# A transformer layer with arccos attention on one core: the first two loop bodies and the order of the key masses

### What does this kernel compute?

```python
q = _l2norm(to_heads(q))
k = _l2norm(to_heads(k))
cos = jnp.einsum('bhsd,bhtd->bhst', q, k)
g_dist = jnp.arccos(jnp.clip(cos, -1.0 + EPS, 1.0 - EPS)) * SPHERE_RADIUS
attn_score = (1.0 + g_dist / BANDWIDTH ** 0.5) ** (-D_INTRINSIC - ALPHA)
n_r = jnp.sum(attn_score, axis=-1)
n_c = jnp.sum(attn_score, axis=-2)
k_tilde = (n_r ** (-A))[..., :, None] * attn_score * (n_c ** (-A))[..., None, :]
probs = k_tilde / jnp.maximum(jnp.sum(k_tilde, axis=-1, keepdims=True), 1e-12)
out = jnp.einsum('bhst,bhtd->bhsd', probs, v)
...
h = h + attn(_layernorm(h)); h = h + ffn(_layernorm(h))
```

### What does the change do?

- In the first body (`it` = -2) the normalisation of the input is done by VectorE, not by GpSimd; the moments of the second group are taken in the same body.
- In the second body (`it` = -1) the scores alternate between banks 0 to 3 and banks 4 to 7, and the value projections come behind the last score. The odd differences are done by VectorE, the even ones by GpSimd. VectorE also does the normalisation, and it does the bias and the square of the projections in place of ScalarE; the two steps that turn the head sums into inverse norms come behind the tanh and arctangent steps on ScalarE.
- In every body with attention output, key masses come one sample at a time, two samples ahead of their use, behind the clips; the scalings of samples 4 to 7 stand between the differences on GpSimd. The copies of the products of samples 2 and 3 go from VectorE to ScalarE. The output's normalisation has one instruction less: the clamp moves into the product. The two bias additions of a pair of values are one instruction.
- In body 0 the bias addition of GpSimd comes behind the first two scalings.

```diff
@@ -823,12 +824,13 @@
 
         POWERS = [(k, step) for k in range(3) for step in ("ln", "exp")]
         POWERS_AT = {2: 3}
-        MASS_AT = {0: 1, 1: 2, 3: 3}
+        MASS_AHEAD = 2
         MOMENTS1_AT = 7
         BACK_AT = 1
         K_AT = {1: (4, 5), 2: (6, 7)}
-        OUT_ON_DVE = {0, 1, 2, 3}
+        OUT_ON_DVE = {0, 1}
         LAST_AT = 3
+        SCALE_AT = {0: (4, 5), 1: (6,), 2: (7,)}
         TURNED_AT = {4: 0, 6: 1, 7: 2, G + 1: 3}
         V_AT = {4: (0,), 5: (1,), 6: (2,), 7: (3,)}
         DOWN_AT = {-1: (0, 1, 2, 3), 1: (4,), 2: (5,)}
...
+        def score_bank(g, s):
+
+            return 4 * (s % 2) if g == 0 else 0
+
+        def values_at(it, s):
+
+            if it < 0:
+                return range(4) if s == G - 1 else ()
+            return V_AT.get(s, ())
...
+            def scale_values(it, s):
+
+                pool.wait_ge(rm_ready, it * G + s + 1)
+                pool.tensor_tensor(vw[0:S, s, :, 0:HD], vw[0:S, s, :, 0:HD],
+                                   vw[0:S, s, :, HD:VD].to_broadcast([S, NH, HD]), ALU.mult).then_inc(vw_ready, 1)
...
             def difference(g, s):
 
                 pool.wait_ge(ln_ready, g * G + s + 1)
-                pool.tensor_tensor(sc[0:S, s, :], lnp[0:S, s % 2, :], sc[0:S, s, :], ALU.subtract).then_inc(x_ready, 1)
+                pool.tensor_tensor(sc[0:S, s, :], lnp[0:S, s % 2, :], sc[0:S, s, :], ALU.subtract
+                                   ).then_inc(x_ready, 1 if g else 2)
...
             def body(it, before, now):
-                out_, score, proj = 0 in now, 1 in now, 2 in now
+                out_, score, proj = 0 in now, 1 in now, 0 in now and 2 in now
+                if out_ and it:
+                    add_bias(it)
                 if out_:
+                    scale_values(it, 0)
+                    scale_values(it, 1)
+                if it == 0:
                     add_bias(it)
-                    scale_values(it, 0)
                 if proj:
                     normalise1(it + 2, range(3))
                 if out_:
-                    scale_values(it, 1)
+                    scale_values(it, 2)
                 if proj:
                     normalise1(it + 2, range(3, NR))
-                if out_:
-                    scale_values(it, 2)
-                if score:
-                    difference(it + 1, 0)
+                if score and not out_:
+                    for s in range(0, G, 2):
+                        difference(it + 1, s)
                 if out_:
                     scale_values(it, 3)
-                if score:
-                    for s in range(1, G - 1):
+                for s in range(G):
+                    if score and out_:
+                        if s == G - 1:
+                            pool.wait_ge(x2_ready, (it + 1) * NR)
                         difference(it + 1, s)
                     if out_:
-                        pool.wait_ge(x2_ready, (it + 1) * NR)
-                    difference(it + 1, G - 1)
+                        for n in SCALE_AT.get(s, ()):
+                            scale_values(it, n)
                 for u in range(4 if 2 in now else 0):
                     q_heads(it + 2, u)
...
+                if s >= 2 and it:
                     act.wait_ge(x_ready, it * G + s - 1)
+                elif s >= 2 and s % 2:
+                    act.wait_ge(first_odd_ready, s // 2)
+                elif s >= 2:
+                    act.wait_ge(x_ready, s)
...
@@ -1061,6 +1081,8 @@
 
                 if step == "tanh":
                     act.wait_ge(x_ready, g * G + 2 * k + 2)
+                    if g == 0:
+                        act.wait_ge(first_odd_ready, k + 1)
...
@@ -1124,13 +1146,16 @@
                     logs(it + 1, n)
                 if 0 in now and 2 not in now:
                     rstd(rstd2, mv2, mv2_ready, it, rstd2_ready, rstd_order(it, 2))
-                for u in range(8 if 2 in now else 0):
+                late_norms = 1 in now and 0 not in now
+                for u in range(8 if 2 in now and not late_norms else 0):
                     qk_raw(it + 2, u)
                     if u == 1 and 0 in now:
                         rstd(rstd2, mv2, mv2_ready, it, rstd2_ready, rstd_order(it, 2))
                     if u == 4:
                         qk_norm(it + 2, 0)
-                if 2 in now:
+                    if u == 5 and now == {2}:
+                        rstd(rstd1, mv1, mv1_ready, it + 3, rstd1_ready, rstd_order(it + 1, 1))
+                if 2 in now and not late_norms:
                     qk_norm(it + 2, 1)
                 if now & {0, 1}:
...
@@ -1141,6 +1166,9 @@
                         angle(it + 1, *ANGLES_AT[u])
                 if 1 in now:
                     act.preload_act_table_set(LN_EXP)
+                    if late_norms:
+                        for k in range(2):
+                            qk_norm(it + 2, k)
...
+                dve.tensor_tensor(vw[0:S, 2 * k:2 * k + 2, :, 0:HD],
+                                  bank(b, 2 * C, S).rearrange("p (s h d) -> p s h d", s=2, d=HD),
+                                  w.v_bias[0:S].rearrange("p (h d) -> p h d", d=HD).unsqueeze(1
+                                  ).to_broadcast([S, 2, NH, HD]), ALU.add).then_inc(v_ready, 1)
...
             def clip(g, s):
+                b0 = score_bank(g, s)
                 dve.wait_ge(s_done, g * 2 * G + 2 * s + 2)
                 dve.tensor_scalar(sc[0:S, s, :].rearrange("p (b n) -> p b n", b=4),
-                                  ps[0:S, 0:4, 0:2 * PAIR], -1.0 + COS_EPS, 1.0 - COS_EPS,
+                                  ps[0:S, b0:b0 + 4, 0:2 * PAIR], -1.0 + COS_EPS, 1.0 - COS_EPS,
...
+            def first_difference(s):
+
+                dve.wait_ge(ln_ready, s + 1)
+                dve.tensor_tensor(sc[0:S, s, :], lnp[0:S, s % 2, :], sc[0:S, s, :], ALU.subtract
+                                  ).then_inc(first_odd_ready, 1)
+
+            def qk_raw(g, u):
+
+                f, hf = UNIT_OF[u]
+                raw = unit_place(u, qT, kT)
+                dve.wait_ge(qk_done, g * 8 + u + 1)
+                dve.tensor_scalar(raw, bank(4 + NUMBER["qk", u] % 4, HALF), w.q_bias[:, f:f + 1], None, ALU.add
+                                  ).then_inc(raw_ready, 1)
+                if u >= 4:
+                    dve.wait_ge(n2_done, g * 2 + 1)
+                dve.wait_ge(raw_ready, g * 8 + u + 1)
+                dve.tensor_tensor(sq[:, u % 4, :], raw, raw, ALU.mult).then_inc(sq_ready, 1)
+
+            def normalise1(g):
+                normalise(x1, h_in, mv1, rstd1, mv1_ready, rstd1_ready, g, x1_ready)
...
+            def key_mass(it, s):
+
+                at = slice(s % 2 * NH, (s % 2 + 1) * NH)
+                place = mass[0:S, s // 2 % 2, at]
+                if s % 2 == 0:
+                    dve.wait_ge(a_ready, it * HV + s // 2 + 1)
+                    dve.wait_ge(v_ready, it * 4 + s // 2 + 1)
+                dve.tensor_reduce(place, sc[0:S, s, :].rearrange("p (h q) -> p h q", q=S), AX.X, ALU.add
+                                  ).then_inc(mass_ready, 1)
+                dve.wait_ge(mass_ready, it * G + s + 1)
+                dve.reciprocal(vw[0:S, s, :, HD], place).then_inc(rm_ready, 1)
...
@@ -1260,15 +1305,13 @@
 
                 pv = bank(4 + NUMBER["out", s] % 4, NH * VS, S).rearrange("p (h d) -> p h d", d=VS)
                 dve.wait_ge(out_tr, it * G + s + 1)
-                dve.tensor_scalar(osum[0:S, s % 2, :], pv[:, :, HD], 1e-12, None, ALU.max).then_inc(osum_ready, 1)
-                dve.wait_ge(osum_ready, it * G + s + 1)
-                dve.reciprocal(osum[0:S, s % 2, :], osum[0:S, s % 2, :]).then_inc(orec_ready, 1)
+                dve.reciprocal(osum[0:S, s % 2, :], pv[:, :, HD]).then_inc(orec_ready, 1)
                 dve.wait_ge(orec_ready, it * G + s + 1)
                 if s >= 4:
                     dve.wait_ge(o_tr, it * HV + s // 2 - 1)
-                dve.tensor_tensor(o[0:S, s % 4, :].rearrange("p (h d) -> p h d", d=HD), pv[:, :, 0:HD],
-                                  osum[0:S, s % 2, :].unsqueeze(2).to_broadcast([S, NH, HD]), ALU.mult
-                                  ).then_inc(o_ready, 1)
+                dve.scalar_tensor_tensor(out=o[0:S, s % 4, :].rearrange("p (h d) -> p h d", d=HD),
+                                         in0=osum[0:S, s % 2, :].unsqueeze(2).to_broadcast([S, NH, HD]), scalar=1e12,
+                                         in1=pv[:, :, 0:HD], op0=ALU.min, op1=ALU.mult).then_inc(o_ready, 1)
 
...
-                if proj:
-                    if not out_:
-                        moments1(it + 2)
+                if out_:
+                    key_mass(it, 1)
+                first = now == {2}
+                second = score and proj and not out_
+                if first:
+                    moments1(it + 2)
+                    normalise1(it + 2)
                 for s in range(G):
                     if out_ and s in OUT_ON_DVE:
```

(52 more changed lines are left out.)

### What does the profiler show before the change?

One profiled execution on the slowest core, in us unless ns is written; L12 is line 12 of the kernel. 1 busy time (PEld: TensorE's weight loads), 2 busy tenths in 40 slices (PEclk: granted clock), 3 DMA queues, 4 the chain that ended last, 5 costly groups with the idle time before them and its releaser, 6 DMA issues.

```text
span 987.1 us, 17715 instructions
## 1 busy us (share of the span) xinstructions
PE 786.0 (80%) x7146; PEld 653.8 (66%) x7146; DVE 624.4 (63%) x1383; ACT 644.7 (65%) x690; POOL 496.9 (50%) x433
## 2 busy tenths in 40 slices
PE   4979573681498989887988889888888898889688
PEld 3844232470386868786778778766877686778587
DVE  0577632452686598559756965786578658856652
ACT  0233111589977987897789778967895898779120
POOL 3353313593575457537655665566466552734021
PEclk9989775786589999999999899999999999989779
DMA  9910002010002001100110011001000100000000
GB/s 295 367 67 1 0 11 78 21 33 0 1 2 65 1 30 32 34 1 30 33 34 1 29 34 33 1 30 35 31 1 29 34 1 29 8 26 1 29 1 28
DMA packets 23425, 37.41 MB, mean 38 GB/s; under 512 B 1408, under 2 KB 20480, under 8 KB 23216
## 3 DMA queue, kind: packets, MB, share of 16 engines
q1 hardware_dynamic: 21344, 29.40, 9.0%
q0 software_dynamic: 2000, 6.88, 2.1%
HBM read 30.57 MB, written 10.75 MB: 42 GB/s over the span
## 4 chain that ended last, share of the span: by engine, by line
PE 39%; DVE 25%; ACT 14%; issue 4%; DVEq 1%; POOL 1%; DMA 0%; SPq 0%; ACTq 0%; POOLq 0%
PE ps L1426 11%; DVE key_mass L1242 6%; DVE scores L1208 5%; PE ps L1342 5%; PE ps L1487 4%; PE ps L1444 4%; PE ps L1361 4%; ACT scores L1064 3%; DVE stats L1156 3%; PE ps L1467 3%; ACT scores L1067 3%; PE ps L1390 2%; PE ps L1457 2%; ACT scores L1085 2%; ACT scores L1082 2%
## 5 line engine op out<-in xcount | busy, mean ns | idle before, releaser
L945 POOL TENSOR_TENSOR scores<-ln_one_plus_cos,scores 82x1312 f32<-82x1312 f32 x64 | 190.4, 2986 | 64.8 <-DVE h_in L1193 42.5
L1242 DVE TENSOR_REDUCE key_mass<-scores 82x16 f32<-82x1312 f32 x64 | 94.9, 1482 | 32.5 <-ACT scores L1085 32.5
L938 POOL TENSOR_TENSOR v_weighted<-v_weighted 82x256 f32<-82x256 f32 x64 | 39.1, 611 | 142.1 <-DVE v_weighted L1245 142.0
L1208 DVE TENSOR_SCALAR scores<-ps 82x1312 f32<-82x1312 f32 x64 | 96.4, 1506 | 18.1 <-PE ps L1361 17.8
L1426 PE MATMUL ps<-x2T,w_gate_up 128*128 128x328 f32 x384 | 94.7, 328 | 15.1 <-DVE oT L1224 11.3
L1224 DVE TENSOR_TENSOR oT<-ps,oT 128x328 f32<-128x328 f32 x96 | 47.6, 496 | 88.1 <-ACT oT L1076 87.3
L1361 PE MATMUL ps<-qT,kT 32*82 32x164 f32 x1024 | 60.2, 356 | 44.9 <-DVE scores L1208 43.0
L1426 PE MATMUL ps<-x2T_lo,w_gate_up 128*128 128x328 f32 x384 | 90.8, 318 | 5.4 <-DVE x2T_lo L1186 5.4
L960 POOL CAST hidden_high<-oT 128x328 fp32r<-128x328 f32 x64 | 29.3, 457 | 128.7 <-DVE oT L1228 128.7
L1426 PE MATMUL ps<-x2T,w_gate_up_lo 128*128 128x328 f32 x384 | 90.6, 317 | 0.0
L1033 ACT ACTIVATE ln_one_plus_cos<-scores 82x1312 f32<-82x1312 f32 x64 | 82.4, 1288 | 7.8 <-POOL scores L945 6.2
(11 more groups left out here) (210 smaller groups left out, 2058.9 us busy)
## 6 DMA issues: line engine op xcount, KB each, us to landing
h_in<-tokens SPq DMA_DIRECT2D x8, 640.0 KB, 4.3
h_bias<-tokens SPq DMA_DIRECT2D x8, 640.0 KB, 4.4
out<-h SPq DMA_DIRECT2D x8, 640.0 KB, 3.4
tokens<-in_txt SPq DMA_DIRECT2D x1, 4928.0 KB, 38.8
patches<-in_patches SPq DMA_DIRECT2D x1, 2304.0 KB, 23.8
patches<-in_patches SPq DMA_DIRECT2D x1, 1536.0 KB, 17.4
h_in<-tokens SPq DMA_DIRECT2D x8, 128.0 KB, 4.3
h_bias<-tokens SPq DMA_DIRECT2D x8, 128.0 KB, 4.4
```

The costliest lines, as they stand in the source:

```text
L945: pool.tensor_tensor(sc[0:S, s, :], lnp[0:S, s % 2, :], sc[0:S, s, :], ALU.subtract).then_inc(x_ready, 1)
L1208: dve.tensor_scalar(sc[0:S, s, :].rearrange("p (b n) -> p b n", b=4), ps[0:S, 0:4, 0:2 * PAIR], -1.0 + COS_EPS, 1.0 - COS_EPS, ALU.max, AL ...
L1242: dve.tensor_reduce(mass[0:S, k % 2, at], sc[0:S, 2 * k + i, :].rearrange("p (h q) -> p h q", q=S), AX.X, ALU.add).then_inc(mass_ready, 1)
```

### How long did it take before?

| | before |
|---|---|
| median of 3 runs | 992.36 us (983.23 to 996.57) |
| the profiled execution's own time | 989.07 us |
| span of that execution | 987.1 us |
| mean granted TensorE clock | 0.905 of full speed |
| busy TensorE / weight load | 786.0 / 653.8 us |
| busy VectorE | 624.4 us |
| busy ScalarE | 644.7 us |
| busy GpSimd | 496.9 us |
| first body's normalisation begins | 159.50 us |
| first key mass of body 0 | 252.74 us |
| first key mass of body 1 | 346.98 us |

### What was predicted before the run?

Each stage had its own limit: GpSimd's normalisations, then its differences (ScalarE's logarithms after the change), then gapless VectorE with TensorE nearly limiting. 5 + 11 + 9 + 1 = 26 us off 992.4 gave 966 us, between 950 and 982.

### What happened to the run time?

The edit saved 3.1% of the run time.

| | before | after |
|---|---|---|
| median of 4 runs | 992.99 us (983.23 to 996.57) | 960.42 us (958.88 to 964.44) |
| ratio, 95% interval | | 0.9693, 0.9618 to 0.9769 |
| the profiled execution's own time | 989.07 us | 961.01 us |
| its span | 987.1 us | 959.2 us |
| its mean granted TensorE clock | 0.905 | 0.918 |

The change makes the kernel 32.6 us faster by the medians. The two traces differ by 27.9 us in span; the rest is the spread of single executions, above all of the kernel before. In the two later comparisons that the experiments belong to, the kernel before took 990.6 us (10 runs) and 988.0 us (7 runs), so a part of the 32.6 us is scatter.

The account below looks back on a forecast made before the run.

Parts of the forecast that it names:

- The first body: First body: six normalisations on the path go from GpSimd, 7.24 us, to VectorE, 2.03 us; 5 us off.
- The second body: Second body: odd differences on VectorE make ScalarE's logarithms the limit, table switch 13 us earlier; 11 us to first key mass.
- The inverse norms behind the angles: Second body: the inverse norms now come on the path to the powers and cost some 2 us.
- The seven middle bodies: Seven bodies with scores and output: VectorE loses 2.4 us of work in each; 1.3 us a body counted, 9 us together.
- the spread of the masses: Seven bodies with scores and output: spreading the key masses adds nothing itself.
- The last body: Last body: about 1 us off.
- The way to a slower kernel: Seven bodies: scalings of samples 6 and 7 hold up products, 42 us against 26, about 1008 us; slower by over 2% 0.03.

### Why the prediction came out right, and where its steps did not

The main cause of the measured gain is shorter waiting in two places. In the first two bodies (18.1 of the 27.9 us between the traces) ScalarE no longer works on the projections ahead of the tanh steps, the scores use two sets of banks, and GpSimd no longer normalises ahead of its differences. In the seven bodies after them (11.8 us), in whose score loops VectorE has almost no idle time, VectorE has less to do. A later start, 1.5, and the last body take 2.0 back. The first two bodies as changed, with all later ones as before, took 973.4 us against 990.6; the changed kernel with the old VectorE work took 977.2 us against 960.4. A part of both sums is not the code's but the clock's, as said below.

- **The first body.** The prediction took 5 us off, for six normalisations that go from GpSimd (7.24 us) to VectorE (2.03). It measured 7.1 us, in three parts. From the first statistics to the first low part of the turned input the way went from 12.2 us to 8.0: 4.2 us for the normalisations. The next stretch, the projections up to the first multiplication of q by its inverse norm, is the same work in the kernel before, in the changed kernel, and in the changed kernel with the key masses of the later bodies back in pairs, which leaves this body alone. In this order (window, length, busy TensorE, weight load, VectorE, ScalarE, GpSimd, clock, DMA share, GB/s):

```profile
168.38:179.54 11.16, 10.45 (x58) 8.60 (x56) 1.71 (x5) 6.50 (x15) 0.00 (x0) 0.73 0.48 141
165.67:174.70 9.03, 8.45 (x59) 6.74 (x57) 4.28 (x17) 6.32 (x15) 0.00 (x0) 0.98 0.52 174
172.42:183.58 11.16, 10.74 (x59) 8.89 (x57) 4.28 (x17) 6.52 (x15) 0.00 (x0) 0.73 0.44 141
```

2.1 us of the gain are the granted clock, 0.98 instead of 0.73; with 0.73 the changed code takes the old time, and the whole body 27.0 us instead of 24.9. The last 0.8 us come from the moments of the second group. Before, their statistics and aggregation stood on VectorE from 185.65 to 188.28 us, and the first clip came behind them; after, they run in the idle time of the first body (169.90 us). This term was in the diff, and the prediction left it out, but of the 2.6 us only 0.8 come out, since the clip now waits 1.67 us for its score:

```profile
182.57 1.52 DVE L1236 TENSOR_SCALAR scores<-ps 82x1312 f32<-82x1312 f32 x1 [1.67 <-PE ps L1424]
```

At nearly the same clock (0.66 and 0.69 over the body) the code gave 32.0 - 27.0 = 5.0 us, the 5 us predicted.

- **The second body: size right by luck, reason wrong.** The prediction moved the table switch 13 us forward and took 2 us back for the inverse norms, 11 us in all. The switch moved 14.9 us and 3.9 came back, 11.0: two misses of 1.9 us that cancel. Its reason, that handing the odd differences to VectorE moves the limit from GpSimd to ScalarE, fell: with all eight differences back on GpSimd the second body took 53.3 us, with them split 53.5. GpSimd's differences had been late before because 7.2 us of its own normalisation stood ahead of them: they began 7.9 us behind the first clip, and 4.2 us behind it with that normalisation gone. What carries the stage is, first, that ScalarE no longer works on the projections before the tanh steps. Before, its last logarithm ended 28.2 us behind the first clip, and 10.2 us of work on the projections (216.34 to 226.60 us) stood between it and the switch; after, the last logarithm ends 23.5 us behind the first clip with the switch right behind it. With the bias, the squares and the inverse norms put back ahead of the tanh steps the body took 73.2 us, more than the 64.5 before, because the projections now come later. Second, the two sets of banks: with one set it took 63.4 us. The two effects are not a sum; each is what the stage loses when that part alone is missing. The prediction moved the table switch forward without naming the order on ScalarE as what allows it, and gave the banks no term.
- **The inverse norms behind the angles.** The prediction put them on the path with 2 us. They took 4.2 us there, 227.05 to 231.25, of which 1.95 us is waiting for the projections and the statistics; the step from switch to first key mass grew by 3.9.
- **The seven middle bodies.** The prediction counted 2.4 us less VectorE work in each and credited 1.3, or 9 us, and it put the spread of the masses at nothing. 11.8 us were measured, body by body 0.3, 2.7, 3.8, 1.1, 2.5, 1.9 and -0.5. The mean clock rose from 0.95 to 0.96 over them, and four kernels with this same code differ by 5.9 us, so the sum is not the code's alone. Bodies with the full clock throughout show its share: 91.1 us in the changed kernel, 93.1 with the old VectorE work, 92.1 with the masses in pairs. The work was worth 2.0 us there and not 1.3, and the step that gave the order nothing failed: it is worth 1.0 us, which the seven bodies together hide, 635.8 us both with pairs at a clock of 0.98 and with single masses at 0.96. No body with both the old work and the old order had the full clock, so the two are not shown as a sum.
- **The last body.** The prediction gave it 1 us less. Its masses took 29.8 us against 27.1, so this step had the wrong sign. The cause is in the order: with pairs that stretch took 25.7 us. With one mass at a time, the second mass comes behind results that wait for TensorE's down projections. There is no clip in this body for VectorE to do meanwhile. The five kernels with single masses took 29.2 to 30.1 us, the three with pairs 25.7 to 27.1. How much of it is the half clock in this stretch is open. The stretch behind it to the end was 2.2 us shorter.

The chain of waits of the changed kernel in the last body (start us, us, what):

```profile
865.74 9.40 PE ps L1509 x64
...
875.59 1.43 DVE key_mass L1292
...
879.48 3.88 PE ps L1509 x16
```

And ScalarE there:

```profile
878.85 2.39 ACT L1107 ACTIVATE scores<-scores 82x2624 f32<-82x2624 f32 x1
884.13 0.44 ACT L1121 ACTIVATE outT<-ps 128x328 f32<-128x328 f32 x1 [2.89 <-PE ps L1522]
884.47 2.39 ACT L1104 ACTIVATE scores<-scores 82x2624 f32<-82x2624 f32 x1
```

The second mass starts 3.7 us behind the first (871.86 and 875.51), where the kernel before needs 1.7. ScalarE idles 2.89 us before the copy that was moved to it from VectorE, and the last power, which the masses of samples 6 and 7 need, stands behind that copy; but it ends at 889.3 us, ahead of the mass of sample 6 (892.90), so no mass waits for it.

- **The way to a slower kernel.** The prediction feared that the scalings of samples 6 and 7 would be held up behind GpSimd's differences. In body 1 they were not: the reciprocals ended at 353.70 and 358.00 us, the scalings began at 353.83 and 358.08. But in body 0 those of samples 2 and 3 were held up, by another work of GpSimd. Its timeline after:

```profile
240.19 3.46 POOL L979 TENSOR_TENSOR h_bias<-h_bias,out_bias 128x1536 f32<-128x1536 f32 x1
243.73 3.63 POOL L987 TENSOR_SCALAR h_in<-h_in,mv,rstd 128x256 f32<-128x256 f32 x3
247.34 0.60 POOL L949 TENSOR_TENSOR v_weighted<-v_weighted 82x256 f32<-82x256 f32 x1
247.93 3.61 POOL L987 TENSOR_SCALAR h_in<-h_in,mv,rstd 128x256 f32<-128x256 f32 x3
251.52 0.60 POOL L949 TENSOR_TENSOR v_weighted<-v_weighted 82x256 f32<-82x256 f32 x1
```

The reciprocal of sample 2 ended at 244.74 us and that of sample 3 at 248.84, 2.6 and 2.7 us before their scalings, and VectorE idled 2.03 us before the next clip. The bias addition behind the first two scalings is paid by the next two. From first key mass to first projection body 0 took 36.9 us, bodies 1 and 2 34.1; but the clock was at half for most of that stretch of body 0 (to 258 us) and full in the other two, and the runs do not part the two causes.

### What carries over to other kernels?

Where an in-order engine must serve two chains, ask which of its entries waits longest for another engine, and put that one last or give it to another engine. Here the bias, the squares and the inverse norms of the projections, put back on ScalarE ahead of the tanh steps, cost 19.7 us, while moving four differences of 3 us each to another engine was worth nothing with the rest in place. Where one engine has no idle time, remove instructions from it: 2.0 us a body here. Compare two orders at the same granted clock: seven bodies took 635.8 us with either order of the masses, and at full clock one body took 91.1 us with one and 92.1 with the other. When a diff moves several things at once, list all that stands ahead of the first instruction of the stage on each engine, and what that instruction will wait for next: 2.6 us of moments were missed that way, and taking them away gave 0.8.

### What did the runs show of the hardware?

A difference on VectorE, which reads two tensors from SBUF, does not run beside a difference on GpSimd. VectorE in the changed kernel:

```profile
194.71 2.08 DVE L1251 TENSOR_TENSOR scores<-ln_one_plus_cos,scores 82x1312 f32<-82x1312 f32 x1 [0.73 <-ACT scores L1054]
...
210.04 1.51 DVE L1251 TENSOR_TENSOR scores<-ln_one_plus_cos,scores 82x1312 f32<-82x1312 f32 x1
```

And GpSimd there:

```profile
192.44 2.96 POOL L955 TENSOR_TENSOR scores<-ln_one_plus_cos,scores 82x1312 f32<-82x1312 f32 x1 [2.72 <-ACT scores L1054]
```

GpSimd ends at 195.40, and VectorE at 196.79, 1.39 us later; with GpSimd idle the same instruction takes 1.51 us. In the kernel with one set of banks it started at 193.25, GpSimd ended at 195.83, and VectorE at 197.20, 1.37 us later. So VectorE stands still until GpSimd is done and then runs nearly its whole length. The Trainium skill, page "SBUF — State Buffer", section "Who interferes with whom", says that a VectorE instruction with two SBUF inputs contends with a GpSimd instruction that reads SBUF, and calls the port pair that they share an exclusive lock; the two traces agree, with 1.39 and 1.37 us left after the release. With all differences on GpSimd, VectorE's six normalisations, each with one tensor from SBUF, took 6.22 us beside them instead of 2.02. The clips, which read PSUM, took the same 1.5 us beside a difference of GpSimd.

The granted TensorE clock moved between its two levels in the middle bodies. Two windows of the changed kernel, the same 20 us of two bodies (PE, PEld, DVE, ACT, POOL busy, PEclk, DMA share, GB/s):

```profile
330.00:350.00 20.00, 17.27 (x314) 14.50 (x313) 19.56 (x29) 19.07 (x13) 13.18 (x12) 1.00 0.11 36
...
512.00:532.00 20.00, 17.49 (x301) 14.36 (x300) 18.30 (x27) 17.92 (x13) 13.23 (x12) 0.91 0.11 36
```

In the first the clock is 2.4 GHz throughout; in the second, 0.91, it fell to 1.2 GHz for 3.4 us, and the way from first key mass to first projection (body 3) took 35.3 us instead of 34.1 (body 1). The kernel before had such a fall in this stretch in each of the bodies 1 to 6, the changed kernel in four of them, the one with masses in pairs in none of bodies 1 to 5. What makes it fall in one body and not in the next, identical one these runs do not show; it is part of the scatter of 6 us between kernels with the same middle bodies.
